# Another instruction order for the five engines and the load queue in a cross-attention and ternary feed-forward kernel

## What was changed

Calls change places in all five lists. The arithmetic, the tiles, the buffers and the number of instructions stay; TensorE's `turn_p` has one more wait, in the last step. Below are the load queue, the loops of the four engines and this wait. The written-out calls ahead of and behind the loops are reordered in the same manner, in `@block.gpsimd`, `@block.scalar`, `@block.tensor` and `@block.vector`.

```diff
--- before.py
+++ after.py
@@ -374,39 +374,39 @@
                 sp.dma_start_transpose(T16, P16[:, :]).then_inc(pt_land, 16)
 
             sp.dma_start(xt[:, 0:QT, :], x_v[:, 0:QT, :]).then_inc(s_x[0], 16)
-            load_k(0)
-            load_k(1)
             load_q(0)
             sp.dma_start(ct[:, 0:KT, :], ctx_v[:, 0:KT, :]).then_inc(s_c[0], 16)
+            load_k(0)
             sp.dma_start(ct[:, KT:NT, :], ctx_v[:, KT:NT, :]).then_inc(s_c[1], 16)
             load_q(1)
             load_wv(0)
             load_wv(1)
+            load_k(1)
             load_q(2)
+            load_wo(0)
+            load_k(2)
             load_q(3)
-            load_k(2)
             load_k(3)
-            load_wo(0)
+            load_wo(1)
             load_q(4)
-            load_k(4)
-            load_wo(1)
             turn_p(0)
-            load_k(5)
             load_q(5)
             sp.dma_start(xt[:, QT:NT, :], x_v[:, QT:NT, :]).then_inc(s_x[1], 16)
+            load_k(5)
+            load_k(4)
+            turn_p(1)
+            load_q(6)
+            load_k(6)
+            load_k(7)
+            load_q(7)
+            turn_p(2)
             sp.wait_ge(ww_done, PAIRS)
             sp.dma_start(fpr[0].rearrange(flat3).rearrange("p (j d) -> p j d", j=HT),
                          W_fc.rearrange("(j p) d -> p j d", p=P)).then_inc(s_ffn[0], 16)
-            turn_p(1)
-            load_q(6)
-            load_q(7)
-            turn_p(2)
-            load_k(6)
-            turn_p(3)
-            load_k(7)
-            turn_p(4)
             sp.dma_start(fpr[1].rearrange(flat3).rearrange("p (t h) -> p t h", t=KC),
                          W_proj.rearrange("(t p) h -> p t h", p=P)).then_inc(s_ffn[1], 16)
+            turn_p(3)
+            turn_p(4)
             for i in range(HEAD, STEPS - 1):
                 turn_p(i + 1)
                 if i == 17:
...
@@ -572,16 +572,15 @@
                 if i in W1_AT:
                     w1_home(W1_AT.index(i))
                 split_p_hi(i + 1)
+                query_norms(i + 3)
                 if i - 1 in T_AT:
                     ternary(T_AT[i - 1])
-                query_norms(i + 3)
-                key_norms(i + 3)
                 if i in LN_AT:
                     ln_rstd(LN_AT[i][1], LN_AT[i][0])
-                if i in CTX_AT:
-                    ctx_low(CTX_AT[i])
+                if i + 1 in CTX_AT:
+                    ctx_low(CTX_AT[i + 1])
+                key_norms(i + 3)
...
             for i in range(HEAD, TAIL):
                 exps(i + 1, 0)
                 o_hi(i, 0)
+                exps(i + 1, 1)
                 q_hi(i + 2)
-                exps(i + 1, 1)
                 home_p(i)
                 k_hi(i + 2)
                 square_q(i + 3)
                 p_hi(i + 1)
+                if i + 1 in CTX_AT:
+                    ctx_copy(CTX_AT[i + 1])
                 o_hi(i, 1)
                 if i + 3 in T_AT:
                     ternary(T_AT[i + 3])
                 square_k(i + 3)
                 if i + 1 in X_AT:
                     x_hi(X_AT[i + 1])
-                if i + 1 in CTX_AT and CTX_AT[i + 1] > 1:
-                    ctx_copy(CTX_AT[i + 1])
             exps(28, 0)
             o_hi(27, 0)
...
             def turn_p(n):
                 pe.wait_ge(pn_done, n + 1)
                 pe.wait_ge(ql_done, min(n + 2, STEPS))
+                if n == STEPS - 1:
+                    pe.wait_ge(ptl_done, n)
                 for t in range(QT):
                     for k in range(KT):
                         last = pe.transpose(bT[0][:, k * SQ + t * P:k * SQ + (t + 1) * P],
...
             for i in range(HEAD, TAIL):
                 scores(i + 1, 0)
@@ -1197,9 +1198,9 @@
                 queries(i + 3)
                 turn_k(i + 2)
                 project(i - 1, 1)
+                keys(i + 3)
                 turn_p(i + 1)
                 attend(i, 1)
-                keys(i + 3)
                 if i + 1 in X_AT:
                     turn_x(X_AT[i + 1])
             scores(28, 0)
@@ -1212,51 +1213,51 @@
             keys(30)
             turn_p(28)
             project(26, 1)
+            project(27, 0)
...
             for i in range(HEAD, TAIL):
                 maxes(i + 1, 0)
                 q_norm(i + 2)
                 maxes(i + 1, 1)
+                if i in X_AT:
+                    x_lo(X_AT[i])
+                recip(i + 1, 0)
+                if i in T_AT:
+                    t_scale(T_AT[i])
+                k_norm(i + 2)
+                if i - 1 in T_AT:
+                    t_compare(T_AT[i - 1])
                 if i - 2 in LN_AT:
                     ln_norm(*LN_AT[i - 2])
-                recip(i + 1, 0)
-                k_norm(i + 2)
-                if i in X_AT:
-                    x_lo(X_AT[i])
+                recip(i + 1, 1)
                 if i in LN_AT:
                     b, call = LN_AT[i]
                     if call > B:
                         dve.wait_ge(x1_done, b + 1)
                     ln_first(b)
                 o_lo(i, 0)
-                if i in T_AT:
-                    t_scale(T_AT[i])
+                rescale(i + 1)
                 q_lo(i + 2)
-                recip(i + 1, 1)
-                if i - 1 in T_AT:
-                    t_compare(T_AT[i - 1])
+                if i % PAIRS == 0 and i >= PAIRS:
+                    residual(i // PAIRS - 1)
                 if i in LN_AT:
                     ln_second(*LN_AT[i])
-                rescale(i + 1)
-                if i % PAIRS == 0 and i >= PAIRS:
-                    residual(i // PAIRS - 1)
                 k_lo(i + 2)
                 split_p_lo(i + 1)
                 p_lo(i + 1)
@@ -1591,22 +1592,22 @@
             maxes(28, 0)
             q_norm(29)
...
```

More of the change, by code:

```diff
@@ L523, in query_norms @@
                 gp.tensor_tensor(rr[:, 0:UT], sse[:, 0:UT], mhalf[:, 0:UT], ALU.pow).then_inc(r_done, 1)
+            ln_rstd(1, 0)
             split_k_hi(0)
-            ln_rstd(1, 0)
             split_k_lo(0)
             split_q_lo(0)
+            key_norms(0)
+            query_norms(0)
             split_k_hi(1)
             split_k_lo(1)
-            key_norms(0)
-            query_norms(0)
             split_q_hi(2)
+            split_q_lo(2)
+            query_norms(1)
+            key_norms(1)
             split_k_hi(2)
             split_k_hi(3)
-            split_q_lo(2)
+            split_p_hi(0)
             split_q_hi(3)
[L538 to L541, removed]
             norm_p(0)
-            ctx_low(0)
             query_norms(2)
             key_norms(2)
-            split_k_hi(4)
+            split_q_hi(4)
+            ctx_low(0)
             split_q_hi(5)
@@ L549, in _ @@
             norm_p(1)
+            split_k_hi(4)
             query_norms(3)
             key_norms(3)
+            split_k_hi(5)
+            split_p_hi(2)
             norm_p(2)
-            split_p_hi(2)
-            split_k_hi(5)
+            split_k_hi(6)
             query_norms(4)
+            split_k_hi(7)
+            key_norms(4)
             split_q_hi(6)
-            key_norms(4)
+            ln_rstd(2, 1)
             norm_p(3)
-            split_k_hi(6)
             split_p_hi(3)
+            split_q_hi(7)
             query_norms(5)
-            split_q_hi(7)
             key_norms(5)
-            ln_rstd(2, 1)
             norm_p(4)
-            split_k_hi(7)
             split_p_hi(4)
@@ L591, in _ @@
             key_norms(31)
-            split_p_hi(30)
+            w2_home(0)
             norm_p(30)
             w2_home(1)
+            split_p_hi(30)
             w2_home(2)
+            norm_p(31)
             w2_home(3)
-            norm_p(31)
             split_p_hi(31)
@@ L749, in _ @@
             wv_copy(2)
-            ctx_copy(0)
+            wv_copy(3)
+            q_hi(0)
             act.wait_ge(s_gg, 1)
             k_hi(0)
-            q_hi(0)
-            wv_copy(3)
             square_q(1)
@@ L763, in _ @@
             ww_hi(2)
+            ww_hi(3)
             k_hi(1)
-            ww_hi(3)
+            square_k(2)
             p_hi(0)
-            square_k(2)
             ww_hi(4)
+            ww_hi(5)
             home_p(0)
-            ww_hi(5)
             exps(1, 1)
             ww_hi(6)
+            q_hi(2)
+            exps(1, 0)
             k_hi(2)
-            exps(1, 0)
-            q_hi(2)
             square_q(3)
@@ L781, in _ @@
             exps(2, 0)
+            o_hi(0, 1)
+            exps(2, 1)
             home_p(1)
-            o_hi(0, 1)
             q_hi(3)
-            exps(2, 1)
             k_hi(3)
             o_hi(1, 0)
+            square_q(4)
             p_hi(2)
-            square_q(4)
+            square_k(4)
             o_hi(1, 1)
-            square_k(4)
             exps(3, 0)
+            home_p(2)
+            exps(3, 1)
             o_hi(2, 0)
-            exps(3, 1)
             q_hi(4)
-            home_p(2)
             k_hi(4)
             square_q(5)
+            o_hi(2, 1)
```

(230 more changed lines are left out.)

30 lines of the change are left out of this document (12 added, 18 removed).

## What the kernel has to compute

```python
q = rmsnorm((layernorm(x) @ Wq).reshape(B, Sq, H, D), gq)
k = rmsnorm((ctx @ Wk).reshape(B, Skv, H, D), gk)
v = (ctx @ Wv).reshape(B, Skv, H, D)
attn = softmax(einsum('bqhd,bkhd->bhqk', q, k) / sqrt(D))
x = x + einsum('bhqk,bkhd->bqhd', attn, v).reshape(B, Sq, H * D) @ Wo
# w1, w2: W_fc, W_proj as round(w / scale) clipped to -1..1, times scale, in groups of 64
h = square(relu(layernorm(x) @ w1.T))
x = x + rmsnorm(h) @ w2.T
```

## Baseline

| | before |
|---|---|
| time, median of 3 runs | 331.03 us (329.01 to 333.62) |
| profiled execution: its time, its span | 331.22 us, 329.4 us |
| TensorE (PE) busy | 310.3 us, 94% |
| VectorE (DVE) busy | 292.7 us, 89% |
| ScalarE (ACT) busy | 274.5 us, 83% |
| GpSimd (POOL) busy | 221.8 us, 67% |
| the chain that ended last | DVE 43%, PE 26%, issue 10%, DMA 7%, POOL 6%, ACT 5% |

### Profiler output for the unedited kernel

The page is one execution under the profiler, slowest core; times in us unless marked ns, Lnnn a source line. Parts: engine busy times, 40 slices in busy tenths (PEclk is TensorE's granted clock), DMA queues, the critical chain, the costliest instruction groups (busy, mean ns, idle before and its releaser), DMA issues.

```text
span 329.4 us, 7982 instructions
## 1 busy us (share of the span) xinstructions
PE 310.3 (94%) x2437; PEld 296.6 (90%) x2437; DVE 292.7 (89%) x650; ACT 274.5 (83%) x1052; POOL 221.8 (67%) x351
## 2 busy tenths in 40 slices
PE   6889979999999999999999999999999989898995
PEld 5878969999998999999999999999899979888894
DVE  3679959998999999999999999999999788789874
ACT  3879759999989799888898998898889988885760
POOL 3777637856686776877776778787788564537552
PEclk9999979999999999999999999999999999999999
DMA  6785432251111111111111411121111411110003
GB/s 192 240 272 161 161 95 51 48 161 33 35 34 32 35 32 36 33 34 32 35 33 34 99 32 34 34 35 32 35 33 34 97 35 34 32 32 2 2 3 127
DMA packets 48491, 20.97 MB, mean 64 GB/s; under 512 B 38720, under 2 KB 47936, under 8 KB 48448
## 3 DMA queue, kind: packets, MB, share of 16 engines
q1 hardware_dynamic: 48160, 20.45, 23.6%
q10 hardware_dynamic: 288, 0.00, 0.0%
HBM read 9.96 MB, written 1.05 MB: 33 GB/s over the span
## 4 chain that ended last, share of the span: by engine, by line
DVE 43%; PE 26%; issue 10%; DMA 7%; POOL 6%; ACT 5%; SPq 1%; POOLq 0%; DVEq 0%; ACTq 0%
DVE P L1378 8%; DVE nb L1357 5%; DVE Ol L1319 4%; DVE qn L1335 3%; DVE ql L1319 3%; DVE kl L1351 3%; DVE PT L1319 3%; DVE kn L1342 3%; DMA Wvr<-P 3%; ACT Pr L673 2%; DMA Wor<-in_L_xattn_Wo 2%; DMA Wqr<-in_L_xattn_Wq 2%; POOL P L472 2%; DVE wneg L1408 2%; PE bT L997 2%
## 5 line engine op out<-in xcount | busy, mean ns | idle before, releaser
L673 ACT ACTIVATE Pr<-bS,nb 128x256 f32<-128x256 f32 x128 | 59.6, 476 | 19.4 <-DVE nb L1357 18.2
L472 POOL TENSOR_SCALAR P<-Pr,rs 128x256 f16<-128x256 f32 x64 | 36.9, 577 | 32.6 <-DVE rs L1364 29.9
L1357 DVE TENSOR_REDUCE nb<-bS 128x2 f32<-128x512 f32 x64 | 43.3, 677 | 1.7 <-PE bS L910 1.7
L463 POOL TENSOR_SCALAR Pr<-Pr,rs 128x256 f32<-128x256 f32 x64 | 32.1, 501 | 18.9 <-DVE rs L1364 15.2
L908 PE MATMUL bO<-PT,ch 128*128 128x256 f32 x128 | 39.3, 307 | 3.2 <-DVE Ol L1319 2.7
L1378 DVE SCALAR_TENSOR_TENSOR P<-Pr,rs,P 128x256 f16<-128x256 f32 x64 | 40.0, 665 | 2.0 <-POOL P L472 1.8
L908 PE MATMUL bY<-WWh,Oh 128*128 128x256 f32 x128 | 38.9, 304 | 0.0
L908 PE MATMUL bS<-kh,qh 128*128 128x256 f32 x128 | 37.4, 292 | 0.8 <-issue 0.5
L687 ACT ACTIVATE PT<-Wvr 128x1024 fp32r<-128x1024 f16 x32 | 34.1, 1065 | 3.9 <-DMA Wvr<-P 3.9
L909 PE MATMUL bY<-WWl,Oh 128*128 128x256 f32 x128 | 36.3, 283 | 0.0
L909 PE MATMUL bS<-kl,qh 128*128 128x256 f32 x128 | 36.1, 282 | 0.0
(11 more groups left out here) (189 smaller groups left out, 1210.4 us busy)
## 6 DMA issues: line engine op xcount, KB each, us to landing
Wqr<-in_L_xattn_Wq SPq DMA_DIRECT2D x8, 256.0 KB, 3.5
Wor<-in_L_xattn_Wo SPq DMA_DIRECT2D x2, 1024.0 KB, 6.3
Wkr<-in_L_xattn_Wk SPq DMA_DIRECT2D x8, 128.0 KB, 3.1
Wvr<-in_L_xattn_Wv SPq DMA_DIRECT2D x2, 512.0 KB, 8.0
WvT<-in_L_ffn_W_fc SPq DMA_DIRECT2D x1, 1024.0 KB, 5.9
Wor<-in_L_ffn_W_proj SPq DMA_DIRECT2D x1, 1024.0 KB, 5.3
out<-xn SPq DMA_DIRECT2D x4, 256.0 KB, 2.2
xt<-in_x SPq DMA_DIRECT2D x1, 768.0 KB, 6.2
```

Source lines behind the costliest of these rows:

```text
L472: last = gp.tensor_scalar(plane(0, t), tile_p(t), rs[1][:, t:t + 1], UNIT, ALU.mult, ALU.mult)
L673: last = act.activation(Pr[u][:, t, :], bS[u][:, t * SKV:(t + 1) * SKV], ACT.Exp, bias=nb[u][:, t:t + 1], scale=1.0, accum_out=su[u][:, t: ...
L1357: dve.tensor_reduce(nb[u][:, :], bS[u][:, :].rearrange("p (t k) -> p t k", t=QT), AX.X, ALU.max, negate=True).then_inc(nb_done[u], 1)
```

## On the chip

Run time went down by 3.9%.

The changed kernel took 318.57 us (median of 4 runs, 317.93 to 319.35) against 331.77 us for the kernel before beside it (329.01 to 333.62): a ratio of 0.961, 95% interval 0.953 to 0.969, or 13.2 us less. The spans of the two profiled executions differ by 11.8 us (329.4 and 317.6 us).

A forecast was written before the change was run, and what follows sets the result against it. VectorE and TensorE were taken to bound the loop together, VectorE later in ternary steps. With 6 us from the loop, 2 us from the start and nothing certain from the end, 331 less 8 gave 323 us, range 318 to 329.

The forecast's parts named there:

- VectorE is the later engine in the steps with ternary work: Loop: VectorE's head-1 split took 1.64 us beside GpSimd's ternary operations, 0.87 without; steps 8.33 us each against 7.79.
- The query norm between the head-1 split and the ternary work takes the overlap away: GpSimd's loop: VectorE's split should run beside small operations, removing up to 0.77 us of VectorE in each of 16 steps.
- the earlier reciprocal: Loop: the change makes the second reciprocal earlier, named together with the query norm's move; no size of its own.
- The gain stops at TensorE's pace of about 7.8 us a step: Loop: VectorE's relief counts only down to TensorE's pace; 6 us counted, since some steps also carry layer norms and turns.
- The bound in the forecast: Loop: the most that could be gained, at most 16 times 0.54, or 8.7 us.
- The transposition behind a 1 MB load: Start: the transposition that held the chain 6.14 us behind a 1 MB load goes ahead of it; 2 us counted.
- The other transposition: Load queue at the start: it took the place behind two 1 MB loads, but later, with slack.
- The reordered end: Calls at the end in new order: counted as nothing certain.

## Afterwards

### Why the prediction was right within its range and wrong in part of its reasons

The forecast was 323 us with a range of 318 to 329; 318.57 us lies at the lower edge. The direction was right. The gain was 13.2 us where 8 were forecast. Of the 11.8 us between the two profiled executions 5.2 came from the loop, 3.3 from the start and 3.3 from the end. In the loop the cause is an earlier operand for GpSimd: with the second exponentials and the second reciprocal each one place earlier in the kernel before, and nothing else changed, the kernel took 324.73 us against 331.54, ratio 0.982 (0.973 to 0.990). At the start it is a transposition that no longer stands behind a 1 MB load (2.8 us in the stretch that it holds), at the end the order of calls behind the loops (about 3 us). These are the steps of the forecast.

*VectorE is the later engine in the steps with ternary work, because its head-1 split meets GpSimd's ternary operations.* The slowing is real, and it is half of what holds the step: the pair of split operations took 1.64 us before and 0.87 us after, and 1.19 us in the kernel before when GpSimd's ternary pair was replaced by shorter one-operand operations. That kernel took 325.32 us (ratio 0.978), but GpSimd's own pair was 0.5 us shorter in it too. What the step left out is that VectorE was not the only bound. A ring of waits runs from VectorE's second reciprocal through GpSimd's split, ternary work and norms back to VectorE's key normalization, and it was only 0.17 us shorter than VectorE's own list.

*The query norm between the head-1 split and the ternary work takes the overlap away, and that is the gain.* This step failed. Made alone in the kernel before, that move brought the split to 0.88 us and the time to 331.41 us, ratio 0.999: GpSimd needed as long as before for its part of the ring (5.5 and 5.9 us by turns, against 5.7), and VectorE waited up to 0.81 us for the key norm. Undone alone in the changed kernel, it cost nothing (318.43 us). The forecast had named the earlier reciprocal only in passing. That move is enough by itself for the gain of the loop: alone in the kernel before it brought the loop from 189.81 to 182.94 us, and the whole change to 184.60. GpSimd gets its operand sooner, so its split and ternary pair move ahead by about half a microsecond relative to VectorE's split, and the ring loses the low part of the queries (0.67 us), which now comes behind the reciprocal. The split still takes 1.22 us; VectorE needs no more relief than that, since TensorE sets the pace (busy 149.35 of 150 us). That the same two calls also carry the gain inside the changed kernel is inferred: they were not put back alone there.

*The gain stops at TensorE's pace of about 7.8 us a step; 6 us in all.* The stop is right: four ternary steps in a row took 7.82 us each, and the loop from step 4 to 27 gained 5.2 us. That 6 came so near is partly luck, as any remedy that frees both VectorE and the ring ends at the same pace. The bound in the forecast is 8.6 us, not 8.7 (16 times 0.54), and it takes 16 slowed steps where the trace of before has 13 pairs over 1.6 us and three of about 1.2.

*The transposition behind a 1 MB load is worth 2 us at the start.* Right in mechanism, somewhat small: the start gained 3.3 us. With the load put back ahead of the transposition in the changed kernel, the stretch from step 1 to step 4 took 28.15 us instead of 25.39, 2.8 us. Part of that price, which the forecast didn't count, is the clock: while all waited for the transposition TensorE was busy 1.08 of 2 us in that kernel, and its granted clock then was 0.89, 0.50 and 0.75 in the next three stretches of 2 us. The other transposition, now behind two 1 MB loads, held nobody: no wait for one stands among those of the start in the changed kernel.

*The reordered end gives nothing certain.* This term was missed: with the old order behind the loops the changed kernel took 321.43 us against 318.57, and its profile 74.7 us instead of 71.4 from step 27 to the end. In the trace of before it could be seen that GpSimd waited 2.06 us for the turned feed-forward weights with the head-1 split of step 28 behind that wait in its list.

### What to carry to other kernels

Where two engines with in-order lists feed each other in a ring, taking contention from one instruction gains only what slack the ring has (0.17 us a step here). Before moving calls, follow the ring once around with the new order and compare it with each engine's own list. Here it was enough to make the operand that starts the other engine's stretch one call earlier, and reordering that stretch alone was not. A call that may wait (a turned weight, a transposed tile) should stand behind the calls that the next step needs, on its engine's list. On the load queue, a transposition that an engine waits for should stand ahead of a large load.

### What was not expected of the hardware

- GpSimd's operations with one operand slow VectorE's two-input operations as well: with GpSimd's ternary pair replaced by one-operand operations (128x256 bf16, 0.41 to 0.45 us), each split operation beside them took 0.61 to 0.66 us, against 0.47 us undisturbed. Beside the two-operand ones (0.68 us) of the kernel before they took 0.83 to 0.93 us.
- Not every GpSimd operation does so. The power operation on 128x4 takes 1.08 us, and in the changed kernel it ran from 214.42 us while the split pair ran from 214.12 for 0.88 us, undisturbed; the second of the two operations lay wholly inside it and took 0.48 us. The Trainium skill, "SBUF — State Buffer", section "🔬 SBUF: two separate sides", describes the shared port as held for a whole instruction; by that the second operation should have been held here, and it was not. The measurement decides.
- The transposition of step 1 took 6.1 us from issue to landing in the kernel before, issued 0.7 us behind a 1 MB load on the same queue, and 3.0 us in the changed kernel without that load. ScalarE waited 3.4 us for it, and then the granted TensorE clock fell: to 0.88, 0.50 and 0.77 in the three stretches of 2 us from 44 us on, after TensorE had been busy 0.38 of the 2 us from 42 us on.
